# Causal attention in two token chunks, with a state matrix and 64x64 quadrant products

**Trace summary.** How to read it: one execution, slowest core, us unless ns; L and a number is a source line. 1 busy time by engine, 2 the same in 40 slices (tenths; PEclk the granted TensorE clock), 3 DMA queues, 4 the chain that set the end, 5 groups by cost and what they waited for, 6 DMA issues and landing times. The chain is left out here.

```text
span 2549.3 us, 36911 instructions
## 1 busy us (share of the span) xinstructions
PE 2153.2 (84%) x11232; PEld 1200.2 (47%) x11232; DVE 1542.9 (61%) x3812; ACT 1344.6 (53%) x2724; POOL 752.3 (30%) x911
## 2 busy tenths in 40 slices
PE   4688888889888889888888988888988888898774
PEld 2344444545544545454554544454445455454342
DVE  2346666666666666666666666666666666666553
ACT  2245555555555555555555555555555555555443
POOL 1013233323323322333332232333233233223222
PEclk8789999999999999999999999999999999999887
DMA  2000000000000000000000000000000000000000
GB/s 80 9 5 1 7 6 6 6 1 5 6 6 6 6 6 0 6 6 6 6 6 4 2 6 6 6 6 6 0 6 6 6 6 6 6 0 3 3 3 4
DMA packets 32019, 17.04 MB, mean 7 GB/s; under 512 B 15600, under 2 KB 31600, under 8 KB 31728
## 3 DMA queue, kind: packets, MB, share of 16 engines
q1 hardware_dynamic: 31984, 16.61, 2.2%
HBM read 12.77 MB, written 3.83 MB: 7 GB/s over the span
## 5 line engine op out<-in xcount | busy, mean ns | idle before, releaser
L546 PE MATMUL bank<-feats,split_hi 128*128 128x468 f32 x736 | 319.4, 434 | 20.2 <-ACT hid L795 18.7
L850 ACT ACTIVATE hid_e<-bank,plain 128x468 f32<-128x468 f32 x512 | 305.3, 649 | 43.9 <-PE bank L547 42.9
L1126 POOL TENSOR_TENSOR parts<-normed,parts 117x256 fp32r<-117x256 f32 x128 | 98.3, 768 | 737.6 <-ACT parts L709 737.6
L1066 DVE TENSOR_TENSOR pair_out<-pair_out,bank 128x468 f32<-128x468 f32 x256 | 163.8, 640 | 242.9 <-ACT pair_out L859 242.7
L1159 POOL TENSOR_TENSOR moe<-moe,pair_out 128x468 f32<-128x468 f32 x192 | 227.9, 1187 | 197.4 <-DVE pair_out L1066 178.6
L547 PE MATMUL bank<-feats,split_lo 128*128 128x468 f32 x736 | 278.6, 378 | 0.0
L661 PE MATMUL bank<-hid_e,plain 128*64 128x468 f32 x1024 | 258.4, 583 | 0.0
L859 ACT ACTIVATE pair_out<-bank,plain 128x468 f32<-128x468 f32 x256 | 167.1, 653 | 158.5 <-PE bank L661 158.5
L497 PE MATMUL bank<-queries,keys 128*117 128x468 f32 x512 | 233.5, 579 | 6.3 <-ACT queries L743 2.9
L435 PE MATMUL bank<-plain,parts 117*128 117x117 f32 x512 | 103.5, 341 | 132.7 <-POOL parts L1126 132.1
L546 PEld LDWEIGHTS bank<-feats,split_hi 128*128 128x128 f32 x736 | 144.5, 196 | 150.4 <-issue 99.7
(11 more groups left out here) (163 smaller groups left out, 4324.4 us busy)
## 6 DMA issues: line engine op xcount, KB each, us to landing
x_in<-x_dram SPq DMA_DIRECT2D x32, 250.0 KB
out_dram<-y_out SPq DMA_DIRECT2D x32, 117.0 KB
h_all<-split_dram SPq DMA_DIRECT2D x1, 2048.0 KB, 7.7
plain<-plain_dram SPq DMA_DIRECT2D x1, 1466.5 KB, 10.8
h_all<-exact_dram SPq DMA_DIRECT2D x1, 960.0 KB, 12.8
```

Source lines behind the costliest of these rows:

```text
L546: mm(to, hi(name, at, 128), v, start=True, stop=False)
L850: fn(hid_e[e % 4][:, :], bank[4 + e % 2][:, 0:N], ACT.Relu, bias=pl("b1e", e, 1)).then_inc(e_relu[e % 4], 1)
L1066: v.tensor_tensor(pair_out[j % 4][:, :], pair_out[j % 4][:, :], bank[6][:, 0:N], ALU.mult)\
```

**Starting point.**

| quantity | value |
|---|---|
| time, median of 3 executions | 2552.6 us (2551.68 to 2553.91) |
| span of the profiled execution | 2549.3 us |
| TensorE matmul busy | 2153.2 us, 84% |
| TensorE weight load busy (overlaps) | 1200.2 us, 47% |
| VectorE busy | 1542.9 us, 61% |
| ScalarE busy | 1344.6 us, 53% |
| GpSimd busy | 752.3 us, 30% |
| mean granted TensorE clock | 0.935 of full |

**Task.**

```python
def _L0_attn_ref(s, Q, E):
    n_t = s.shape[1]
    qs = jnp.einsum('bti,hij->bhtj', s, Q)
    Omega = jnp.einsum('bhtj,buj->bhtu', qs, s)
    mask = jnp.tril(jnp.ones((n_t, n_t), dtype=s.dtype))
    Omega = Omega * mask
    es = jnp.einsum('hij,buj->bhui', E, s)
    r = jnp.einsum('bhtu,bhui->bti', Omega, es)
    return r

h = h + _L0_attn_ref(_layernorm(h, axis=-1), L0_attn_Q, L0_attn_E)
```

**Patch.** Stage B is computed in two chunks of tokens, 0 to 63 and 64 to 116. The product of a query with all earlier keys of the first chunk is replaced, for queries of the second chunk, by a 64x64 state matrix: the sum over the first 64 tokens of the outer product of a token with itself. Only the two diagonal blocks of omega are still made, as products with 64 rows of contraction and 64 output partitions, two sequences at a time, on the four quadrants of the array (one product of four in each second set is made 128 wide). They are masked with one 64-column triangle. Zed becomes a product with the state for the second chunk and quadrant products with the masked blocks. There are two rounds of omega and zed for a group, not four. The split into high and low parts is dropped in stage B: VectorE writes the normalised tokens twice, side by side, and they are transposed as plain fp32, so the fold product and two ScalarE and GpSimd steps go. Queries are one plain fp32 product with 64 rows of contraction, on alternate row halves. The result has a buffer of its own, and the ORDER table is written anew on all engines: on TensorE it goes from 4 omega and 4 zed steps to 2 and 2, and VectorE and ScalarE steps of all stages are moved.

```diff
-        normed = {s: sb(f"normed{s}", [128, GF]) for s in LN}
+        normed = {s: sb(f"normed{s}", [128, 2 * GF if s == B_ else GF]) for s in LN}
+        feats[B_] = sb("keys", [128, N + HB - HN])
+        state = sb("state", [128, G * 128])
...
-            def keys_step(n, it, s, k):
-                pe.wait_ge(feats_made[B_], n(B_))
-                mm(bank[1][:, 0:N], pl("fold"), feats[B_][:, :].bitcast(F32), start=True, stop=True).then_inc(keys_psum, 1)
+            def state_step(n, it, s, k):
+                for b in range(G):
+                    early = double(b, slice(0, HB))
+                    for half_ in range(2):
+                        last = mm(bank[1][64 * half_:64 * half_ + 64, b * F:(b + 1) * F], early, early, start=True, stop=True)
+                last.then_inc(state_psum, 1)
 
             def query(n, it, s, p):
...
-                mm(to, hi("q0", p * 128, 128), feats[B_][:, :], start=True, stop=False)
-                mm(to, lo("q0", p * 128, 128), feats[B_][:, :], start=False, stop=True).then_inc(q_psum, 1)
...
+                mm(bank[p % 2][:, 0:N], pl("q0", p * 128, 128, rows=rows), feats[B_][rows, 0:N], start=True,
+                   stop=True).then_inc(q_psum, 1)
...
+            def omega_step(n, it, s, k):
+                if k == 0:
+                    pe.wait_ge(q_made, n(B_, 4))
+                else:
+                    pe.wait_ge(z_made, n(B_, NBP, k))
+                for b in (2 * k, 2 * k + 1):
+                    for par in range(2):
+                        rows = slice(64 * par, 64 * par + 64)
+                        for c in range(2):
+                            m = 2 * HB if b % 2 == par == c == 0 else HB
+                            last = mm(bank[par][HB * c:HB * c + m, pair_half(b)],
+                                      feats[B_][rows, b * L + c * HB:b * L + c * HB + m], asked(rows, b, c),
+                                      start=True, stop=True)
+                        if b % 2:
+                            last.then_inc(om_psum[par], 1)
+
+            def zed_step(n, it, s, k):
+                pe.wait_ge(om_masked[0], n(B_, NBP, k + 1))
+                pe.wait_ge(om_masked[1], n(B_, NBP, k + 1))
+                every = slice(0, 128)
+                for b in (2 * k, 2 * k + 1):
+                    mm(bank[1][:, pair_half(b)], state[:, b * 128:(b + 1) * 128], asked(every, b, 1), start=(b % 2 == 0),
+                       stop=False, skip_group_check=True)
+                for b in (2 * k, 2 * k + 1):
+                    for par in range(2):
+                        mm(bank[0][64 * par:64 * par + 64, pair_half(b)], double(b, slice(0, HB)),
+                           omega[par][0:HB, pair_half(b)], start=True, stop=True)
+                    for par in range(2):
+                        last = mm(bank[1][64 * par:64 * par + 64, pair_half(b)], double(b, slice(HB, L)),
+                                  omega[par][HB:L, pair_half(b)], start=False, stop=True, skip_group_check=True)
                 last.then_inc(z_psum, 1)
...
+            def state_step(n, it, s, k):
+                act.wait_ge(state_psum, n(B_))
+                to = state[:, :].rearrange("j (b c i) -> j b c i", b=G, c=2)
+                for half_ in range(2):
+                    rows = slice(64 * half_, 64 * half_ + 64)
+                    last = fn(to[rows, :, half_, :], bank[1][rows, 0:GF].rearrange("j (b i) -> j b i", b=G), ACT.Copy)
+                last.then_inc(state_made, 1)
...
+                if y == B_:
+                    v.tensor_tensor(normed[y][tok, :].rearrange("p (b c f) -> p b c f", b=G, c=2),
+                                    per_seq(centered[y][tok, :]).unsqueeze(2).to_broadcast([L, G, 2, F]),
+                                    rstd[y][tok, :].unsqueeze(2).unsqueeze(3).to_broadcast([L, G, 2, F]),
+                                    ALU.mult).then_inc(ln_normed[y], 1)
+                    return
...
+            def omega_step(n, it, s, k):
+                dve.wait_ge(z_psum, n(B_, NBP, k))
+                by_head = lambda ap: ap.rearrange("u (h t) -> u h t", t=HB)
                 for par in range(2):
+                    dve.wait_ge(om_psum[par], n(B_, NBP, k + 1))
+                    v.tensor_tensor(by_head(omega[par][:, :]), by_head(bank[par][:, 0:PW]),
+                                    pl("tri").unsqueeze(1).to_broadcast([128, 2 * NP0, HB]), ALU.mult)\
                         .then_inc(om_masked[par], 1)
```

More of the change, by code:

```diff
@@ L36 @@
 NW = 2
+HB = 64
+HN = L - HB
+NBP = G // 2
+PW = 2 * NP0 * HB
 W1N = L - WS
@@ L43 @@
 STAGES = 5
-SPLIT = {"conv": TP * 128, "q0": NH0 * F, "w1c": (E0 + 1) * 128, "wq": 128, "wk": 128, "w1e": E1 * 128}
-PLAIN = {"ident": 128, "causal": L, "band": L, "e0": NP0 * F, "gwc": E0, "w2c": E0 * F, "w2s": 128,
+SPLIT = {"conv": TP * 128, "w1c": (E0 + 1) * 128, "wq": 128, "wk": 128, "w1e": E1 * 128}
+PLAIN = {"ident": 128, "tri": HB, "band": L, "q0": NH0 * F, "e0": NP0 * F, "gwc": E0, "w2c": E0 * F, "w2s": 128,
          "w3c": 3 * F, "eb3": F, "wv": 2 * F, "fold": 128, "wp": F, "ones_bd": 32, "gwe": E1, "w2e": E1 * F, "b2e": E1 // 2,
@@ L73 @@
     "pe": (
[8 rows of a table removed]
[8 rows of a table added]
     ),
     "act": (
[8 rows of a table removed]
[8 rows of a table added]
     ),
     "dve": (
[7 rows of a table removed]
[6 rows of a table added]
     ),
     "pool": (
-        "D.variance.0 E.variance.0 D.normalise.0 E.normalise.0 C.variance.0 D.window_k.0 E.weights.0 "
-        "C.normalise.0 E.expert_out.0 E.expert_out.1 E.expert_out.2 E.expert_out.3 E.expert_out.4 E.expert_out.5 "
-        "E.expert_out.6 C.weights.0 E.expert_out.7 A.conv.0 E.variance2.0 A.variance.0 A.normalise.0 "
+        "D.variance.0 D.normalise.0 E.variance.0 E.normalise.0 D.window_k.0 E.weights.0 E.expert_out.0 "
+        "C.variance.0 E.expert_out.1 E.expert_out.2 C.normalise.0 E.expert_out.3 E.expert_out.4 E.expert_out.5 "
+        "E.expert_out.6 C.weights.0 E.expert_out.7 A.conv.0 E.variance2.0 A.variance.0 "
     ),
@@ L207, in tower @@
         rstd = {s: sb(f"rstd{s}", [128, G]) for s in LN}
-        normed = {s: sb(f"normed{s}", [128, GF]) for s in LN}
[L209 to L218, removed]
+        normed = {s: sb(f"normed{s}", [128, 2 * GF if s == B_ else GF]) for s in LN}
+        squares = {s: normed[s][:, 0:GF] for s in LN}
+        parts = {s: sb(f"parts{s}", [128, G * 128], F32R) for s in range(C_, E_ + 1)}
+        feats = {s: sb(f"feats{s}", [128, N], F32R) for s in range(C_, E_ + 1)}
+        feats[B_] = sb("keys", [128, N + HB - HN])
+        state = sb("state", [128, G * 128])
+        queries = sb("queries", [128, G * NP0 * L + HB])
+        omega = [sb(f"omega{i}", [128, PW]) for i in range(2)]
+        zed = sb("zed", [128, G * NP0 * L])
+        result = {B_: sb("result_b", [128, 2 * L])}
         NE = {C_: E0, E_: E1}
@@ L293, in tower @@
         ln_normed = {s: sem(f"ln_normed{s}") for s in st}
-        parts_hi = {s: sem(f"parts_hi{s}") for s in st}
-        parts_lo = {s: sem(f"parts_lo{s}") for s in st}
+        parts_hi = {s: sem(f"parts_hi{s}") for s in range(C_, E_ + 1)}
+        parts_lo = {s: sem(f"parts_lo{s}") for s in range(C_, E_ + 1)}
         feats_psum = {s: sem(f"feats_psum{s}") for s in st}
         feats_made = {s: sem(f"feats_made{s}") for s in st}
-        keys_psum = sem("keys_psum")
-        keys_made = sem("keys_made")
+        state_psum = sem("state_psum")
+        state_made = sem("state_made")
         q_psum = sem("q_psum")
@@ L354, in hg, with double @@
             return h_all[tok, bass.ds((it - s) * GF, GF)]
+        def double(b, rows, n=F):
+            return normed[B_][rows, b * 128:b * 128 + n]
         def norm_of(s):
@@ L432, in to_features @@
                     pe.wait_ge(h_ready[A_], n.most(A_, 0))
-                pe.wait_ge(parts_lo[s], n(s))
+                pe.wait_ge(ln_normed[s] if s == B_ else parts_lo[s], n(s))
                 for b in range(G):
-                    last = nc.tensor.transpose(to[:, b * L:(b + 1) * L], parts[s][tok, b * 128:(b + 1) * 128].bitcast(F32),
-                                               ident[tok, 0:L])
+                    of = double(b, tok, 128) if s == B_ else parts[s][tok, b * 128:(b + 1) * 128].bitcast(F32)
+                    last = nc.tensor.transpose(to[:, b * L:(b + 1) * L], of, ident[tok, 0:L])
                 last.then_inc(feats_psum[s], 1)
@@ L469, in conv_out @@
                 last.then_inc(conv_turned, 1)
-            def keys_step(n, it, s, k):
-                pe.wait_ge(feats_made[B_], n(B_))
-                mm(bank[1][:, 0:N], pl("fold"), feats[B_][:, :].bitcast(F32), start=True, stop=True).then_inc(keys_psum, 1)
-            def query(n, it, s, p):
-                if p == 1:
-                    pe.wait_ge(keys_made, n(B_))
-                elif p >= 2:
-                    pe.wait_ge(q_made, n(B_, 4, p - 1))
-                to = bank[p % 2][:, 0:N]
```

(77 more changed lines are left out.)

**Estimate beforehand.** TensorE and its fixed step order were taken as the bound, 88% busy. Saving 7.6 us a group, 240 us for 32 groups, counted at three quarters as 180 us, gave 2370 us, between 2270 and 2465 us.

**After the run.** Change in run time: -1.0%.

The changed kernel takes 2526.3 us, against 2553.3 us: a ratio of 0.9899, with a 95% interval of 0.9885 to 0.9913. It is 27 us faster, where 180 us had been forecast, and it lies outside the stated range of 2270 to 2465 us.

What follows compares the result with a forecast made beforehand.

Steps and rivals of the forecast that it cites:

- The work saved by quadrants and state: Stage B on TensorE: queries, state, omega and zed at 10.3 to 14.1 us against 18.6 us, saving 4.5 to 8.3 us a group.
- the forecast's lower price of 1.9 us: Quadrant products of omega or zed, each 1.9 us a group if row halves overlap too, which no profile row showed.
- upper price of 3.8 us: Quadrant products of omega or zed, each 3.8 us a group if they overlap only in pairs.
- the price of a query: Stage B on TensorE: one plain fp32 product of 468 columns at 0.89 us, as an omega product; four take 3.6 us.
- The clock: Slower case at a group's turn: low clock 25 us longer, some 10 us a group lost, about 2630 us; slower chance 0.07.
- the terms behind the 180 us: TensorE work, GpSimd wait, fewer VectorE masks and rounds: 7.6 us a group, 240 us for 32 groups, three quarters counted.
- the three quarters: Share of the 240 us saving counted, giving 180 us, since waits between steps that TensorE hides would partly come out.
- The waits: Ahead of the transposes TensorE waits 3.2 us a group for GpSimd's lower half; about 1.2 us goes for the attention stage.

**Why the prediction was wrong.**

The main cause of the small gain is TensorE's granted clock. It falls to 1.2 GHz at the turn of each group, where stage B of the next group begins. The new query products contract over 64 of 128 rows, and with them it stays there longer: 626 us of the run, where it had been 331 us. With the queries made over all 128 rows and nothing else altered but a halving in their eviction, the changed kernel took 2335.4 us, not 2526.3 us. In the kernel before, plain fp32 queries over 128 rows took 2551.1 us and over 64 rows 2713.3 us.

- **The work saved by quadrants and state was about right, toward the costly end.** The forecast put queries, state, omega and zed at 10.3 to 14.1 us a group, against 18.6 us. The changed kernel spends 16.6 us, much of it at half clock; in the run with full-row queries the same products come to 13.7 us: queries 5.1, omega 3.6, the wide zed products 2.2, the quadrant ones 2.2, the state 0.7 (parts rounded). The quadrant products of zed overlap four ways in the trace, with four records side by side and the next four 0.26 us later, and they cost near the forecast's lower price of 1.9 us. Omega stayed near its upper price of 3.8 us: in each step its one 128-wide product ran alone for 0.6 us before the others. The Trainium skill (TensorEngine Tiling (Array Packing), Tiling Modes) has 64x64 as four tiles that work independently. For zed the trace agrees.
- **The step that failed is the price of a query, and with it the clock of what follows.** A query was taken as 0.89 us, from omega products that run mostly at the high clock, as if the new products left the clock as it was. In the changed kernel the four took 5.7 us of TensorE a group, not 3.6 us, with 1.93 us for each of the last two at the turn examined. What followed was slow too: the first omega step took 3.13 us against 1.73 us for the second, and a set of four transposes 1.04 us against 0.56 us in the run with full-row queries. In that run the fourth query took 0.96 us.
- **The clock had been named, and weighed too lightly.** The forecast gave it as the strongest way to a slower time, with a chance of 0.07 for slower, if the small products and new waits lengthened the low stretch by 25 us a group. It grew by (626 - 331)/32 = 9 us a group on average, and what lengthened it was the half-row queries. If half of the added low time is lost, as an estimate, that is 147 us over the run; with it added back, the 27 us gained would have been 174 us, near the 180 us forecast. This does not confirm the terms behind the 180 us: the three quarters that it kept of the saving were not tested. The direct measurement, full-row queries, gives 219 us under the kernel before, with a clock (0.954) somewhat above the one of before (0.935).
- **The waits did shrink.** Ahead of its transposes TensorE had waited 3.2 us a group for the low parts of GpSimd, 2.8 us of it at the turn of a group, and the forecast counted 1.2 us as saved; now the longest wait there is 0.5 us. Ahead of the output product of stage C a wait of 1.6 us for VectorE stands where 0.8 us for ScalarE had stood. TensorE's busy share in the steady stretch rose from 88% to 93%: the idle time was turned into slow work. Waits do not explain how long the clock stays low: in the run with full-row queries the gaps of 0.52 and 0.83 us ahead of the queries were the same.
- **Busy is not the same as at full clock.** In one low stretch of the changed kernel TensorE was busy for 16.30 of 16.50 us and granted 0.50 throughout. The Trainium skill (TensorE: Matmul & The Clock Gate, Why this matters for your kernels) advises to keep TensorE busy without pause to get the full clock. This case does not agree.

What stays open: what makes the clock fall at each turn, which it does with full-row queries too; why the low level lasted through the steps behind the queries (omega, transposes, value products), which the run with full-row queries does at the high clock; whether half-row products overlapped in pairs throughout would have kept the low stretch short; and what the new step order is worth by itself. None of these was tried.

**What to carry to other kernels.**

When a contraction needs only half of the rows, look at the granted clock before calling the smaller product free: here the same 468 columns over 64 rows instead of 128 cost 162 us (2713.3 against 2551.1 us), and in the changed kernel using the second copy of the data that already lay on the other rows, with the result halved where it is evicted anyway, won 191 us. If TensorE's busy time rises while its work falls, read the clock of the stretch first, and then what ran when it fell. In a forecast, price products that stand where the clock is low at that clock, and ask whether they will help it to rise.

**What the runs showed of the hardware.**

- A busy TensorE is not necessarily granted the full clock: 16.30 of 16.50 us busy at 0.50 in the changed kernel, 16.10 of 16.50 us at 0.50 in the old kernel with half-row queries.
- Half-row products do not always bring the low level: in the run with full-row queries the quadrant products of omega and zed, most of them several side by side, stand in a stretch of 17.00 us at a clock of 1.00, busy throughout.
- The cost of the low level can be read from two runs: 626 us against 215 us at it, and 191 us of time between them, a little under one half of the difference.
